# A two-layer vision tower on one core: the second attention is prepared inside the first feed-forward, two images' convolution is taken forward, and identity transposes are added in two ramps

### What is the reference?

```python
# x: 32 images x 128 tokens x 192 features, float32
h = L0_tok(x)                   # depthwise convolution over 7 tokens, 192x192 product, layer norm, relu
h = h + L0_attn(layernorm(h))   # 12 heads, causal, scores of features scaled by W_qk, output product W_o
h = h + L0_ffn(layernorm(h))    # tokens 0 to 5 of each image: pairs of five experts with gates (768 hidden);
                                # the other tokens: gelu(x @ W1 + b1) @ W2 + b2, 768 hidden
h = h + L1_attn(layernorm(h))   # 12 heads of 16 features, own q, k, v weights for each head, product W_out
h = h + L1_ffn(layernorm(h))    # gelu(x @ W1 + b1) @ W2, 768 hidden
```

### What does the change do?

In mixing, steps 3 to 11 of the convolution of images 2 and 3 move to earlier places in VectorE's order, and TensorE turns the identity 22 times before the first scores. In feed-forward 0, from which attention 1 follows, TensorE now makes the folded weights at units 11 and 12, ScalarE copies them out of PSUM, GpSimd clears the attention's buffers, and VectorE and GpSimd do the statistics of images 0 to 3 and the centring of images 0 to 2 in the last three units. Attention 1 starts two steps later in its own count, and TensorE turns the identity eight times in each of three ramp steps. The functions `variance`, `centre_heads`, `fold_scores` and `fold_outputs` in the feed-forward repeat what the attention's own did; buffers and semaphores that both phases use are made ahead of them.

```diff
@@ block.vector of the mixing phase @@
             ln1_b(0, 0)
+            convolve(1, 3, 5)
             ln1_a(1, 1)
             ln2_a(0, 0)
-            convolve(1, 3, 4)
+            convolve(1, 5, 6)
             ln2_b(0, 0)
...
+            convolve(1, 6, 8)
             ln2_a(1, 1)
...
             row_max(0, 0, 0)
-            convolve(1, 4, 6)
             row_max(0, 0, 1)
-            convolve(1, 6, 8)
+            convolve(1, 8, TAP_STEPS)
             row_max(0, 0, 2)
             low_part(1, 1)
             scale_0(1, 1)
-            convolve(1, 8, TAP_STEPS)
             inverse_sum(0, 0)
@@ block.tensor of the mixing phase @@
             transpose_xn(0, 0, False)
+            for _ in range(22):
+                nc.tensor.transpose(ring[0][:, 0:L], ident[:], ident[:])
             scores(0, 0)
@@ feed_forward_phase: gpsimd, vector, scalar, tensor @@
                 add_b2(NPAIR - 1)
+                for i in range(XBUF):
+                    nc.gpsimd.memset(xp[i][:], 0.0).then_inc(set_up, 1)
+                    pool.wait_ge(set_up, 2 * i + 1)
+                    nc.gpsimd.memset(xp[i][:, :, :, ONE], 1.0).then_inc(set_up, 1)
+                nc.gpsimd.memset(keep["att_nmax"][:], 0.0).then_inc(set_up, 1)
+                for k in range(AHEAD + 1):
+                    pool.wait_ge(var_ready, k + 1)
+                    nc.gpsimd.tensor_tensor(a_rstd[:, k % 2:k % 2 + 1], a_mv[:, k % 2, 1:2], nhalf[:],
+                                            ALU.pow).then_inc(a_rstd_ready, 1)
...
+                if first and u == NPAIR - 3:
+                    dve.wait_ge(res_stored, 16 * NCLS)
+                    variance(0)
+                    variance(1)
+                if first and u == NPAIR - 2:
+                    centre_heads(0)
+                    centre_heads(1)
+                    variance(2)
+                if first and u == NPAIR - 1:
+                    centre_heads(2)
+                    variance(3)
             add_to_h(NPAIR - 1)
...
+                if first and u == FOLD_AT + 1:
+                    act.wait_ge(aqk_in_bank, 1)
+                    nc.scalar.activation(aqk[:].rearrange("m g l -> m (g l)"), cls_ps[:, 0:GR * 128], ACT.Copy,
+                                         scale=SCALE).then_inc(aqk_ready, 1)
+                if first and u == FOLD_AT + 2:
+                    act.wait_ge(mvo_in_bank, 1)
+                    nc.scalar.activation(mvo[:, 0, :], cls_ps[:, 0:D], ACT.Copy)
+                    nc.scalar.activation(mvo[0:PACK[1], 1, :], cls_ps[0:PACK[1], D:2 * D], ACT.Copy)
...
+                if first and u == FOLD_AT:
+                    fold_scores()
+                if first and u == FOLD_AT + 1:
+                    fold_outputs()
@@ attention_phase @@
-        FIRST, LAST = -5, B + 3
+        FIRST, LAST = -3, B + 3
...
-            for i in range(XBUF):
-                nc.gpsimd.memset(xp[i][:], 0.0).then_inc(set_up, 1)
...
-            for k in range(B):
+            for k in range(AHEAD + 1, B):
                 rstd_of(k)
...
-                if t == FIRST:
-                    dve.wait_ge(set_up, 2 * XBUF + 1)
-                if 0 <= t + 4 < B:
+                if AHEAD <= t + 4 < B:
                     centre(t + 4)
...
-                if 0 <= t + 5 < B:
+                if AHEAD < t + 5 < B:
                     variance(t + 5)
...
-            act.wait_ge(aqk_in_bank, 1)
-            nc.scalar.activation(aqk[:], bank[:, 0:GR, 0:128], ACT.Copy, scale=SCALE).then_inc(aqk_ready, 1)
...
-            fold_weights()
+            def keep_warm(n):
+                for _ in range(n):
+                    nc.tensor.transpose(bank[:, 2 * ROWS - 1, 0:L], ident[:], ident[:])
+
             for t in range(FIRST, LAST):
+                if -3 < t < 1:
+                    keep_warm(8)
                 scored, weighted = min(max(t + 2, 0), B), min(max(t + 1, 0), B)
```

More of the change, by code:

```diff
@@ L861 @@
 ROWS = 4
+XBUF, AHEAD = 5, 3
 GR = H // ROWS
@@ L982, in feed_forward_phase @@
             res_stored = sem("res_stored")
+            set_up = sem("set_up")
+            aqk_in_bank = sem("aqk_in_bank")
+            mvo_in_bank = sem("mvo_in_bank")
+            aqk_ready = sem("aqk_ready")
+            a_stats, a_mv, a_rstd, xp = keep["att_stats"], keep["att_mv"], keep["att_rstd"], keep["att_xp"]
+            aggr_step, var_ready = keep["att_aggr_step"], keep["att_var_ready"]
+            a_rstd_ready, xp_ready = keep["att_rstd_ready"], keep["att_xp_ready"]
+            aqk, mvo = keep["att_aqk"], keep["att_mvo"]
         block = ctx.enter_context(nc.Block())
@@ L988, in feed_forward_phase @@
         LOW_AT, HIGH_AT = UNIT0 + NEXP, UNIT0 + NEXP + 1
+        FOLD_AT = HIGH_AT + 2
         @block.sync
@@ L1098, in add_to_h, with variance, centre_heads @@
                 nc.vector.tensor_tensor(hp, out_ps[:, :, D:2 * D], hp, ALU.add).then_inc(h_added, 1)
+            def variance(k):
+                nc.vector.bn_stats(a_stats[:], h[:, k, :])
+                dve.drain()
+                nc.vector.bn_aggr(a_mv[:, k % 2], a_stats[:]).then_inc(aggr_step, 1)
+                dve.wait_ge(aggr_step, k + 1)
+                nc.vector.tensor_scalar(a_mv[:, k % 2, 1:2], a_mv[:, k % 2, 1:2], EPS_LN, None, ALU.add).then_inc(var_ready, 1)
+            def centre_heads(k):
+                dve.wait_ge(set_up, 2 * XBUF + 1)
+                dve.wait_ge(a_rstd_ready, k + 1)
+                q = k % 2
+                nc.vector.tensor_scalar(xp[k][:].rearrange("l g p d -> l (g p) d")[:, :, 0:HD],
+                                        h[:, k, :].rearrange("l (i d) -> l i d", i=H), a_mv[:, q, 0:1], a_rstd[:, q:q + 1],
+                                        ALU.subtract, ALU.mult).then_inc(xp_ready, 1)
             steps = [0]
@@ L1409, in step, with fold_scores, fold_outputs @@
                     class_high()
+                if first and u == FOLD_AT:
+                    fold_scores()
+                if first and u == FOLD_AT + 1:
+                    fold_outputs()
+            def fold_scores():
+                pe.wait_ge(att_in, 16 * ATT_LOADS)
+                pe.wait_ge(res_ready, 1)
+                for g in range(GR):
+                    ins = nc.tensor.matmul(cls_ps[:, 128 * g:128 * g + 128], att["wq"][:, g, :], att["wk"][:, g, :],
+                                           start=True, stop=True)
+                ins.then_inc(aqk_in_bank, 1)
+            def fold_outputs():
+                pe.wait_ge(aqk_ready, 1)
+                for t, n in enumerate(PACK):
+                    for g in range(GR):
+                        ins = nc.tensor.matmul(cls_ps[0:n, D * t:D * t + D], att["wv"][:, g, 128 * t:128 * t + n],
+                                               att["wo"][:, g, :], start=(g == 0), stop=(g == GR - 1))
+                ins.then_inc(mvo_in_bank, 1)
             transpose_x(1, 1)
@@ L1442, in attention_phase @@
         GL = GR * L
[L1443 to L1447, removed]
+        KBUF = 3
+        stats, mv, rstd, xp = keep["att_stats"], keep["att_mv"], keep["att_rstd"], keep["att_xp"]
         kt = [sb(f"kt{i}", [128, GR, L]) for i in range(KBUF)]
@@ L1450, in attention_phase @@
         qm = sb("qm", [128, GR, L])
-        nmax = sb("nmax", [L, GR, ROWS, 32])
+        nmax = keep["att_nmax"]
         probs_t = [sb(f"probs_t{q}", [L, ROWS, GL]) for q in range(2)]
@@ L1456, in attention_phase @@
         ot = [sb(f"ot{q}", [128, 2, L]) for q in range(2)]
-        aqk = sb("aqk", [128, GR, 128])
-        mvo = sb("mvo", [128, 2, D])
+        aqk, mvo = keep["att_aqk"], keep["att_mvo"]
         bank = psum("bank", [128, 8, BANK])
@@ L1466, in groups @@
             return bank[:, b, 0:GL].rearrange("m (g l) -> m g l", g=GR)
-        set_up = sem("set_up")
         ff_in = sem("ff_in")
@@ L1474, in attention_phase @@
         STORED = B - 4 * PAIR
[L1475 to L1478, removed]
+        aggr_step = keep["att_aggr_step"]
+        var_ready = keep["att_var_ready"]
+        rstd_ready = keep["att_rstd_ready"]
+        xp_ready = keep["att_xp_ready"]
         x_in_bank = sem("x_in_bank")
@@ L1525, in pre_rstd_of @@
                                         ALU.pow).then_inc(pre_rstd_ready, 1)
-            for i in range(XBUF):
-                nc.gpsimd.memset(xp[i][:], 0.0).then_inc(set_up, 1)
-                pool.wait_ge(set_up, 2 * i + 1)
-                nc.gpsimd.memset(xp[i][:, :, :, ONE], 1.0).then_inc(set_up, 1)
-            nc.gpsimd.memset(nmax[:], 0.0).then_inc(set_up, 1)
-            for k in range(B):
+            for k in range(AHEAD + 1, B):
                 rstd_of(k)
@@ L1661, in pre_double_ends @@
                 nc.scalar.activation(pre_xf[u][:, :, D:2 * L], pre_xf[u][:, :, L:D], ACT.Copy).then_inc(pre_ends_ready, 1)
-            act.wait_ge(aqk_in_bank, 1)
-            nc.scalar.activation(aqk[:], bank[:, 0:GR, 0:128], ACT.Copy, scale=SCALE).then_inc(aqk_ready, 1)
-            act.wait_ge(mvo_in_bank, 1)
```

(14 more changed lines are left out.)

### Where does the old version spend its time?

The page is one execution under the profiler, slowest core; times in us unless marked ns, Lnnn a source line. Parts: engine busy times, 40 slices in busy tenths (PEclk is TensorE's granted clock), DMA queues, the critical chain, the costliest instruction groups (busy, mean ns, idle before and its releaser), DMA issues. The chain is left out here.

```text
span 990.8 us, 23830 instructions
## 1 busy us (share of the span) xinstructions
PE 937.1 (95%) x9172; PEld 827.1 (83%) x9172; DVE 746.1 (75%) x2231; ACT 587.7 (59%) x1826; POOL 354.5 (36%) x279
## 2 busy tenths in 40 slices
PE   1889999999999999999999899997999999899997
PEld 1668888888888887888878899996888888699997
DVE  6897888888888867866845866573788888687874
ACT  2565775756756746576565466352566666475563
POOL 2356578667655443544622221121111112011110
PEclk9899999999999999999999999997999999999999
DMA  8558968977870000000004700002000000000100
GB/s 187 106 145 169 179 120 175 177 147 156 169 148 6 2 1 2 1 2 2 1 2 85 193 1 2 1 5 59 2 3 2 3 3 3 1 18 25 33 25 32
DMA packets 29131, 59.24 MB, mean 60 GB/s; under 512 B 3430, under 2 KB 20890, under 8 KB 28764
## 3 DMA queue, kind: packets, MB, share of 16 engines
q0 software_dynamic: 7056, 38.54, 19.7%
q1 hardware_dynamic: 21964, 19.18, 8.0%
HBM read 54.27 MB, written 3.15 MB: 58 GB/s over the span
## 5 line engine op out<-in xcount | busy, mean ns | idle before, releaser
L612 ACT ACTIVATE probs<-s_ps,nmax 128x128 f32<-128x128 f32 x384 | 141.1, 434 | 2.6 <-DVE nmax L411 2.4
L606 ACT ACTIVATE probs_t<-ring 128x512 f32<-128x512 f32 x96 | 50.4, 598 | 130.5 <-PE ring L760 130.5
L1229 ACT ACTIVATE gf_f<-hid_ps_f,b 128x256 f32<-128x256 f32 x192 | 79.5, 465 | 79.3 <-PE hid_ps_f L1308 78.0
L284 POOL TENSOR_TENSOR rstd<-mv,nhalf 128x1 f32<-128x1 f32 x32 | 59.8, 1869 | 161.3 <-DVE mv L373 161.3
L411 DVE CUSTOM_DVE_ANT_0 s_ps<-s_ps,mask 128x128 f32<-128x128 f32 x384 | 99.0, 321 | 15.8 <-PE s_ps L734 14.7
L298 POOL TENSOR_TENSOR probs<-probs,rinv 128x1536 f32<-128x1536 f32 x32 | 91.6, 2861 | 47.6 <-DVE rinv L419 47.6
L612 ACT ACTIVATION_READ_ACCUMULATOR probs<-s_ps,nmax 128x1 f32 x384 | 105.6, 275 | 0.0
L357 DVE SCALAR_TENSOR_TENSOR conv<-x_pad,taps,conv 96x512 f32<-96x512 f32 (+1 forms) x108 | 103.9, 982 | 2.0 <-ACT conv L628 2.0
L1028 POOL TENSOR_TENSOR rstd_f<-mv_f,nhalf 128x2 f32<-128x2 f32 x28 | 28.3, 1012 | 192.2 <-DVE mv_f L1071 192.2
L620 ACT ACTIVATE g<-ring 128x512 f32<-128x512 f32 (+1 forms) x160 | 92.9, 608 | 0.8 <-PE ring L774 0.8
L1089 DVE TENSOR_TENSOR gl_f<-gf_f,gh_f 128x512 fp32r<-128x512 f32 x96 | 66.0, 694 | 35.0 <-ACT gh_f L1234 33.9
(11 more groups left out here) (215 smaller groups left out, 2579.3 us busy)
## 6 DMA issues: line engine op xcount, KB each, us to landing
wte_acc<-in_wte POOLq DMA_DIRECT2D x49, 768.0 KB, 10.0
cls_a<-in_a SPq DMA_DIRECT2D x10, 576.0 KB, 11.1
out<-h SPq DMA_DIRECT2D x16, 192.0 KB, 2.0
x_pad<-in_x SPq DMA_DIRECT2D x2, 768.0 KB, 15.6
g<-in_w_o SPq DMA_DIRECT2D x1, 1152.0 KB, 5.7
g<-in_w_o SPq DMA_DIRECT2D x2, 576.0 KB, 9.3
raw<-in_ffn_w SPq DMA_DIRECT2D x2, 576.0 KB, 5.5
x_pad<-in_x SPq DMA_DIRECT2D x4, 192.0 KB, 6.7
```

Source lines behind the costliest of these rows:

```text
L612: ins = nc.scalar.activation(probs[:, q, i, :], s_ps[:, j, L * (i % HG):L * (i % HG) + L], ACT.Exp, bias=nmax[:, q, i:i + 1], scale=-1.0, ...
L1229: ins = nc.scalar.activation(gf[:, c, :], hid_ps[i][:, T2 * (c % 2):T2 * (c % 2) + T2], ACT.Gelu, bias=b1[:, c:c + 1])
```

### How fast was the old version?

| what | before |
|---|---|
| median of three runs | 992.52 us |
| the profiled execution's own time | 992.63 us |
| its span in the profile | 990.8 us |
| TensorE busy (matmul) | 937.1 us, 95% |
| VectorE busy | 746.1 us, 75% |
| ScalarE busy | 587.7 us, 59% |
| GpSimd busy | 354.5 us, 36% |
| mean granted TensorE clock | 0.984 of full speed |

### What did the forecast say?

TensorE was taken to bound the kernel's body. Gains of 2.5 (start), 3.5 (6.7 less 2.4 for folds, less 0.8 for the delayed addition) and 0.5 sum to 6.5 us, so 986.0 us, range 981.5 to 990.0.

### Did it help?

The kernel now needs 0.51% less time.

Seven runs of the changed kernel have a median of 987.33 us (984.04 to 988.66) against 992.16 us of the kernel before (990.61 to 993.79). The ratio is 0.9949, with a 95% interval of 0.9938 to 0.9960: 4.8 us, or 0.5%, faster. The profiled execution has a span of 986.9 us, 3.9 less than before. The median lies inside the forecast range (981.5 to 990.0) and 1.3 us above the forecast of 986.0.

The account below looks back on a forecast made before the run.

Parts of the forecast that it names:

- The start: Start of mixing: the 2.39 us wait for a convolution and part of a half-clock penalty go, a gain of 2.5 us.
- The ramp to the first scores: From attention's start to its first scores: about 3 us remain instead of 9.7, a gain of 6.7 us.
- The folds: Weight folds moved into the feed-forward where TensorE is full: 0.91 + 3.95 us at half clock become a 2.4 us cost.
- The delayed addition: End of feed-forward 0: new VectorE work delays the last-but-one addition to h, costing about 0.8 us.
- The next steps: The next two steps after attention's first scores: if the clock recovers earlier, about 0.5 us more gained.
- The way to slower: Clock falls anyway, 24 identities take 6 us, start's gain lost, folds and delay cost 3.2: about 996 us; slower over 0.3%: 0.04.

### Why was the prediction right in time, and where its terms were off?

The kernel went from 992.16 to 987.33 us (ratio 0.9949, interval 0.9938 to 0.9960); 986.0 us had been forecast. The main cause is that two ramps got shorter, each by work taken out of its chain. The attention phase reached the maxima of its image 3 after 17.96 us instead of 26.56, since its statistics, centring, memsets and folded weights were ready, and VectorE's convolution for images 2 and 3 was done before TensorE asked for it, which brought the first maximum of image 1 from 49.91 to 47.01 us. Run alone, either part gained 3.5 us (988.73 us, ratios 0.9963 and 0.9960). Together they gained 4.8. One part of the new work stood badly: at the end of feed-forward 0 it came ahead of an addition that TensorE waits for. With that work moved behind the addition, the same kernel took 983.10 us, 8.8 less than before; the traces place only a part of that further gain at the addition.

That the forecast came within 1.3 us is partly luck. In the profiled executions the start, the ramp and the folds as measured make 2.9 + 8.6 less 2.7, so 8.8 us, where 7.3 had been counted. What brought that down to 4.0 was in part not in the sum: 1.5 us of low clock in mixing and 2.2 us in feed-forward 1; 1.9 us went at the delayed addition, forecast as 0.8, and 0.8 us came back in smaller steps.

- **The start: 2.5 us was the term, and 2.9 was measured.** The reason held: the maxima of image 1 hang on a chain through VectorE and GpSimd. Leaving the 22 identities out slowed the first scores from 2.17 to 4.11 us and moved those maxima by 0.09 us only; the kernel took 987.20 us (ratio 0.9947), as with them. So the gain at those maxima is the convolution's place. By the end of mixing the profiled execution held 1.4 us of the 2.9: the clock was at 0.50 from 66 to 69 us, behind a wait of 1.96 us for a convolution after which it had stayed up in the kernel before. With the start's part alone, the profiled execution had the clock up there and around 367 us, and held 4.6 us at that point.
- **The ramp to the first scores: "about 3 us instead of 9.7".** The count was of what is left in the chain once memsets, statistics, centring and folds are done ahead. Measured 3.24 instead of 9.68 us. The term of 6.7 was 6.4.
- **The folds: 2.4 us, measured 2.7.** Moved into a stretch where TensorE is full, they cost what they take: the projection of pair 11, ahead of them, came 2.05 us earlier than before, that of pair 13, behind them, 0.61 us later, which makes 2.66; their own rows say 0.85 and 2.13 us. The 2.4 came from halving 0.91 + 3.95 us as half-clock work, but the clock fell only at 681.4 us, behind the first fold: its 0.91 us were at full clock.
- **The delayed addition: 0.8 us was the term, and 0.35 or 1.9 was measured.** The new VectorE work was to hold up the last-but-one addition to h. The last projection itself came only 0.35 us later, since the two centrings and the statistic filled 0.86 us in which VectorE had waited for that pair's products. But TensorE's idle time rose from 1.41 to 1.76 us, and in the profiled execution its clock fell and the projection took 3.57 us instead of 2.33, its second half 1.85 instead of 1.48. Attention began 1.57 us later for it, 1.9 with the 0.35. Two of four profiled kernels with the delay show this fall, none of four without it; the other two wait the same 1.76 us and lose the 0.35 alone. Four profiles a side are too few to show that the longer wait makes the clock fall. Low clock at the start of feed-forward 1 (1.5 us) stands in two of four profiles with the delay and in none of four without, but not in the same two, and nothing links the two places. Over the runs the kernel with the work moved behind the addition was 4.2 us faster (987.33 against 983.10), more than these rows hold: three of its five runs had a granted clock of 0.996 to 0.998, so little low clock also ahead of the moved work, where the two kernels are alike. What the delay itself costs is known as 0.35 us and, where the clock falls, 1.9; the rest of the 4.2 stays open.
- **The next steps: 0.5 us, measured about 1.4.** From the maxima of image 0 to those of image 3 the ramp took 13.71 us instead of 15.15, with the clock at 1.00. Another 0.7 us came between the first scores and the first maxima (1.01 us instead of 1.73), which makes the ramp's 8.6. The clock is the smaller share of it: identities alone in the old ramp took it to 24.73 us, against 26.56 and 25.26 in two profiles of that ramp without them, and the kernel to 990.89 us (ratio 0.9986); preparation without identities took it to 20.48. With both it is 17.96. In the total of the changed kernel the 24 identities cannot be seen: without them 988.34 us, ratio 0.9948.
- **Not in the sum: feed-forward 1.** It gave back 2.2 us of the 6.2 that the kernel had gained when it began. 1.55 went by pair 1, while the clock stood at 0.50 between 861 and 865 us after the same idle rows that left it at 1.00 in the kernel before. Another 0.7 went over the following pairs, at 7.45 us each instead of 7.40; all profiled kernels with the preparation show it, and the traces do not say why.
- **The way to slower** supposed that the clock would fall anyway and that the start's gain would be lost. Clock falls did come, in other places, and took back some 4.6 us of the profiled execution (1.5 in mixing, 1.6 at the last projection, 1.55 in feed-forward 1), but a fall cost 1 to 2 us here, and the ramp's 8.6 us outweigh them. The 996 us do not quite follow from their own terms: 6 for the identities and 3.2 for folds and delay, less the ramp's 6.7, lead from 992.5 to 995.0.

The waits of 1.76 us before the last projection show how little one profile says of a gap: four profiled kernels have the same wait, and the clock falls behind it in two. Behind a wait of 1.96 us in mixing it falls in four of eight. The runs of the changed kernel alone spread over 4.6 us. The Trainium skill, in "TensorE: Matmul & The Clock Gate", Part 1, says that the moment at which the clock rises in a burst of matmuls depends on where the first of them lies relative to a monitor that runs on its own, and that it varies from run to run. The falls here vary in a like way, by those two of four; that they have the same reason is not shown.

### What carries over to other kernels?

Before moving work of a later phase into the tail of an earlier one, look for the additions and copies that the bottleneck engine waits for, and put the moved work behind them: the kernel that did so was the fastest here (983.10 us against 987.33), though the traces place only 0.35 to 1.9 us of that at the addition. Shortening the chain to the first real work of a phase (9.68 to 3.24 us) gave more than holding the clock over it: filler on TensorE alone gave 1.4 us in the old ramp, and in the changed kernel leaving it out at either ramp made no difference to the total that can be measured. Moving work into a full stretch costs its full time; it pays only if the chain that it leaves is longer than that. And before two single profiles are compared, list the stretches of low clock in both: the 4.0 us between the two here are a gain of 8.8 less 5.6 us of losses, plus 0.8 of small steps.

### What did the runs show of the hardware?

- The profile's clock row isn't enough at the start: the kernel before has the granted clock at 1.00 from 20 to 30 us, and the first scores take 4.11 us there, as those of image 1 did at 0.50. Behind 4.87 us of identities they take 2.17.
- Falls of the clock move between executions. The profiled execution before had it low around 40 to 46, 367 to 370, 555 to 558 and 681 to 698 us; the changed one around 32 to 35, 66 to 69, 366 to 369, 677 to 680 and 861 to 864 us. Among the ten runs of the kernel with the start's part alone, a mean granted clock of 0.991 goes with 985.2 us and one of 0.983 with 992.1 us.
- A short stretch at half clock costs up to half of its length when TensorE is full (1.55 us at 861 to 865) and nothing that shows where other engines set the pace: the changed kernel had the clock low from 32 to 35 us, the kernel with the centring moved had it at 1.00 there, and the first maximum of image 1 came at 47.01 and 46.97 us.
